# Picking every twelfth column's rows with one-hot products on TensorE in two of five pools

### Which function is being tuned?

```python
def _pool_max(h, edge_src, edge_dst):
    pooled = jax.ops.segment_max(h[edge_src], edge_dst, num_segments=N)
    cnt = jax.ops.segment_sum(jnp.ones((edge_dst.shape[0],), h.dtype), edge_dst, num_segments=N)
    return jnp.where((cnt > 0)[:, None], pooled, jnp.zeros((), h.dtype))
...
h1 = jax.nn.relu(embeddings @ Wp1.T + bp1)
p1 = _pool_max(h1, edge_src, edge_dst)
x = jax.nn.relu(jnp.concatenate([embeddings, p1], axis=1) @ Wm1.T + bm1)
p2 = _pool_max(x, edge_src, edge_dst)
y2 = jax.nn.relu(jnp.concatenate([x, p2], axis=1) @ Wm2.T + bm2)
x = _layernorm(y2 + x, ln2_g, ln2_b)
p3 = _pool_max(x, edge_src, edge_dst)
y3 = jax.nn.relu(jnp.concatenate([x, p3], axis=1) @ Wm3.T + bm3)
x = _layernorm(y3 + x, ln3_g, ln3_b)
```

### Which lines change?

In the second and third max pool the columns 37, 49, ..., 385 (30 of 391) are not gathered. SyncE loads each such column's 128 source nodes, broadcast to all partitions. VectorE compares them with the node numbers, in seven operations of up to four blocks (128x512), into one-hot matrices in a ring of four places. TensorE multiplies each one-hot block (as the stationary operand) by its block of `A` and sums the 25 fp32 products in a PSUM bank, and VectorE's pooling step reads that bank instead of a slot.

```diff
+PICKED = list(range(37, TILES - 5, 12))
+QUADS = -(-BLOCKS // 4)
...
+def picked_in(s):
+
+    return PICKED if s[:2] == ("runs", "max") and s[2] > 1 else []
...
 # GpSimd
+                        if j in picked_in(s):
+                            continue
                         pool.indirect_dma_start(
                             run_slot(k), None, src,
                             bass.IndirectOffsetOnAxis(ap=run_idx[s[1]][:, j:j + 1], axis=0)).then_inc(landed[k], 16)
...
 # SyncE
+                    far = 0
                     for g in range(TURNS):
+                        while far < len(picked_in(s)) and picked_in(s)[far] // 4 - 10 <= g:
+                            if far >= 4:
+                                sp.wait_ge(quad_made, QUADS * (picks_before(n) + far - 3))
+                            sp.dma_start(far_src[:, far % 4, :], picks[far:far + 1, :].to_broadcast([P, P])).then_inc(far_in[far % 4], 16)
+                            far += 1
...
 # TensorE
+                        def pick_rows(c):
+
+                            x = picks_before(n) + c
+                            if c >= 2:
+                                pe.wait_ge(pooled, m * TILES + PICKED[c - 2] + 1)
+                            for g in range(QUADS):
+                                pe.wait_ge(quad_made, QUADS * x + g + 1)
+                                for b in range(4 * g, min(4 * g + 4, BLOCKS)):
+                                    last = nc.tensor.matmul(PS[:, (2, 5)[c % 2], 0:D], quads[:, (QUADS * x + g) % 4, b % 4, :], A[:, b, :],
+                                                            start=(b == 0), stop=(b == BLOCKS - 1))
+                                last.then_inc(picked if g == QUADS - 1 else quad_used, 1)
+
+                        pick_now = 0
                         for i in range(BLOCKS + 1):
+                            while pick_now < len(picked_in(s)) and 4 * (s[2] - 1) * (i - 1) + 3 > PICKED[pick_now] - 12:
+                                pick_rows(pick_now)
+                                pick_now += 1
...
+                        for c in range(pick_now, len(picked_in(s))):
+                            pick_rows(c)
...
 # VectorE
+                    def make_quads():
+
+                        x0 = picks_before(n)
+                        for c in range(len(picked_in(s))):
+                            dve.wait_ge(far_in[c % 4], 16 * (far_before(n, c % 4) + c // 4 + 1))
+                            for g in range(QUADS):
+                                z = QUADS * (x0 + c) + g
+                                if z >= 4:
+                                    if (z - 4) % QUADS == QUADS - 1:
+                                        dve.wait_ge(picked, (z - 4) // QUADS + 1)
+                                    else:
+                                        dve.wait_ge(quad_used, (z - 4) // QUADS * (QUADS - 1) + (z - 4) % QUADS + 1)
+                                size = min(4, BLOCKS - 4 * g)
+                                src = far_src[:, c % 4, :].rearrange("p (o e) -> p o e", o=1).to_broadcast([P, size, P])
+                                at = node_id[:, 4 * g:4 * g + size].rearrange("p (k o) -> p k o", o=1).to_broadcast([P, size, P])
+                                V.tensor_tensor(quads[:, z % 4, 0:size, :], src, at, ALU.is_equal).then_inc(quad_made, 1)
+                                yield
...
-                        dve.wait_ge(landed[k], 16 * (landings(n, k) + j // SLOTS + 1))
+                        if j in picked_in(s):
+                            dve.wait_ge(picked, picks_before(n) + PICKED.index(j) + 1)
+                            fresh = PS[:, (2, 5)[PICKED.index(j) % 2], 0:D]
+                        else:
+                            dve.wait_ge(landed[k], 16 * (landings(n, k) + columns(s, k, j + 1)))
+                            fresh = run_slot(k)
                         if j == 0:
                             dve.sem_inc(pooled, 1)
                         else:
                             dve.wait_ge(pooled, m * TILES + j)
-                            V.scalar_tensor_tensor(run_slot(k), run_slot((j - 1) % SLOTS), run_rst[:, j:j + 1], run_slot(k),
+                            V.scalar_tensor_tensor(run_slot(k), run_slot((j - 1) % SLOTS), run_rst[:, j:j + 1], fresh,
                                                    fade, join).then_inc(pooled, 1)
+                        if j >= 13 and j % 12 in (0, 1, 3, 5, 7, 9, 11):
+                            next(quads_inside, None)
                         if m == 0 or j % 4 == 3:
                             next(work_inside, None)
```

More of the change, by code:

```diff
@@ L95, in made, with gnn_kernel @@
     return {k: v * BLOCKS for k, v in each.items()}
-def gnn_kernel(nc, edges, runs, xN, weights, biases, bias_rows, out, table, table_rel, table_typ, stash, step_rows, prefix):
+def picked_in(s):
+    return PICKED if s[:2] == ("runs", "max") and s[2] > 1 else []
+def gnn_kernel(nc, edges, runs, picks, xN, weights, biases, bias_rows, out, table, table_rel, table_typ, stash, step_rows, prefix):
     PLAN = plan()
@@ L168, in gnn_kernel @@
         run_idx = {n: sb(f"run_{n}", [P, TILES], I32) for n in ("max", "rel", "typ")}
+        node_id = sb("node_id", [P, BLOCKS])
+        far_src = sb("far_src", [P, 4, P], I32)
         run_rst = sb("run_rst", [P, TILES])
@@ L214, in gnn_kernel @@
         first_col = AM[:, 18 * SPAD + 400:18 * SPAD + 402]
+        quads = ring[:].rearrange("p (g k e) -> p g k e", g=4, k=4)
         load_int = ring[:, 0:4 * TILES].bitcast(I32).rearrange("p (a j) -> p a j", a=4)
@@ L325, in gnn_kernel @@
         fix_made = sem("fix_made")
+        far_in = [sem(f"far_in{k}") for k in range(4)]
+        quad_made = sem("quad_made")
+        quad_used = sem("quad_used")
+        picked = sem("picked")
         fixed = sem("fixed")
@@ L375, in tables, with columns, picks_before, far_before @@
             return sum(1 for s in PLAN[:n] if s[0] == "embed" or s[:2] == ("runs", "max") or s[0] == "finish" and s[1] < LAYERS - 1)
-        def columns(k):
-            return len(range(k, TILES, SLOTS)) if k < SLOTS else 0
+        def columns(s, k, upto=TILES):
+            return sum(1 for j in range(k, upto, SLOTS) if j not in picked_in(s)) if k < SLOTS else 0
+        def picks_before(n):
+            return sum(len(picked_in(s)) for s in PLAN[:n])
+        def far_before(n, k):
+            return sum(len(picked_in(s)[k::4]) for s in PLAN[:n])
         def landings(n, k):
             return (before(n, ("attention",)) * len(range(k, STEPS, AHEAD))
-                    + before(n, ("runs",)) * (columns(k) + (1 if k < BLOCKS else 0)))
+                    + sum(columns(s, k) + (1 if k < BLOCKS else 0) for s in PLAN[:n] if s[0] == "runs"))
         def drained(n, q):
@@ L437, in _ @@
             pool.memset(ones_parts[:], 1.0)
+            pool.iota(node_id[:], pattern=[[P, BLOCKS]], base=0, channel_multiplier=1,
+                      allow_small_or_imprecise_dtypes=True)
             pool.tensor_copy(identb[:], ident[:]).then_inc(consts, 1)
@@ L1058, in _ @@
                             if i < BLOCKS:
-                                pe.wait_ge(landed[i], 16 * (landings(n, i) + columns(i) + 1))
+                                pe.wait_ge(landed[i], 16 * (landings(n, i) + columns(s, i) + 1))
                                 if i >= 2:
@@ L1092, in turn_ends @@
                         def turn_ends(b):
-                            pe.wait_ge(landed[b], 16 * (landings(n, b) + columns(b) + 1))
+                            pe.wait_ge(landed[b], 16 * (landings(n, b) + columns(s, b) + 1))
                             if b:
@@ L1623, in inside @@
                                 yield
-                    work_inside = inside()
+                    def make_quads():
[14 more added lines that the diff above has]
+                                yield
+                    work_inside, quads_inside = inside(), make_quads()
                     for j in range(TILES):
                         k = j % SLOTS
-                        dve.wait_ge(landed[k], 16 * (landings(n, k) + j // SLOTS + 1))
+                        if j in picked_in(s):
[4 more added lines that the diff above has]
+                            fresh = run_slot(k)
                         if j == 0:
@@ L1755, in _ @@
                         for b in range(BLOCKS):
-                            dve.wait_ge(landed[b], 16 * (landings(n, b) + columns(b) + 1))
+                            dve.wait_ge(landed[b], 16 * (landings(n, b) + columns(s, b) + 1))
                             dve.wait_ge(mm_out, o0 + BLOCKS)
@@ L1946, in run_rows, with picked_rows @@
     return np.stack([d[1:], d[:-1], *rest]).reshape(5, P, TILES)
+def picked_rows(rows):
+    import numpy as np
+    return np.ascontiguousarray(rows[2][:, PICKED].T)
 def kernel(**inputs):
@@ L1995 @@
     e = put("edges", edge_rows(a["src"], a["dst"]))
-    runs = put("runs", run_rows(a["src"], a["dst"], a["edge_type_2"], a["edge_type_8"]))
```

(4 more changed lines are left out.)

### Where does the old version spend its time?

How to read it: one execution, slowest core, us unless ns; L and a number is a source line. 1 busy time by engine, 2 the same in 40 slices (tenths; PEclk the granted TensorE clock), 3 DMA queues, 4 the chain that set the end, 5 groups by cost and what they waited for, 6 DMA issues and landing times.

```text
span 5134.7 us, 55804 instructions
## 1 busy us (share of the span) xinstructions
PE 2274.7 (44%) x12472; PEld 1570.9 (31%) x12472; DVE 2867.5 (56%) x8608; ACT 1029.4 (20%) x2805; POOL 3262.8 (64%) x3348
## 2 busy tenths in 40 slices
PE   3120340005200577778777787777920006971100
PEld 2020230003100455556555565555720003431000
DVE  7754243335443678887788877888634332124433
ACT  1000100001000243334333353333510003430000
POOL 4767677776777467772777737776057773027776
PEclk6565655556555789999999999999965557985555
DMA  5556566665666433332333323333156663236665
GB/s 181 190 172 220 180 200 205 205 199 171 206 206 205 142 110 106 106 106 76 98 105 106 105 75 100 105 104 99 47 193 205 205 206 101 90 139 205 207 205 188
DMA packets 273899, 780.32 MB, mean 152 GB/s; under 512 B 64561, under 2 KB 95794, under 8 KB 269746
## 3 DMA queue, kind: packets, MB, share of 16 engines
q0 software_dynamic: 159984, 437.08, 30.3%
q1 hardware_dynamic: 113602, 339.68, 16.9%
HBM read 459.57 MB, written 316.93 MB: 151 GB/s over the span
## 4 chain that ended last, share of the span: by engine, by line
PE 29%; DVE 10%; POOL 10%; issue 7%; DMA 6%; ACT 1%; DVEq 1%; POOLq 0%; ACTq 0%; SPq 0%
POOL HC L471 10%; PE PS L1219 9%; PE PS L1211 7%; DVE W L1811 4%; PE PS L1145 3%; DMA HC<-table_typ,run_typ 3%; PE PS L927 3%; DMA HC<-table_rel,run_rel 3%; PE PS L1200 2%; DVE HC L1875 2%; DVE work L1819 1%; DVE score L1819 1%; PE PS L921 1%; PE PS L1107 1%; DVE HC L1634 1%
## 5 line engine op out<-in xcount | busy, mean ns | idle before, releaser
L1634 DVE SCALAR_TENSOR_TENSOR HC<-HC,run_rst 128x256 f32<-128x256 f32 x1950 | 946.7, 485 | 1401.0 <-DMA HC<-table,run_max 738.5
L471 POOL DMA_INDIRECT HC<-table,run_max x1173 | 1159.8, 989 | 461.7 <-issue 314.3
L449 POOL DMA_INDIRECT HC<-table,idx_src x648 | 636.1, 982 | 429.1 <-DMA table<-B 207.0
L1049 PE MATMUL PS<-ident,HC 128*128 128x128 f32 x10 | 3.4, 446 | 1608.6 <-DVE HC L1634 1608.6
L449 POOL DMA_INDIRECT X<-table,idx_src x600 | 579.8, 966 | 184.3 <-issue 131.2
L1875 DVE SCALAR_TENSOR_TENSOR HC<-HC,fcol,PS 128x257 f32 x1248 | 592.6, 475 | 156.6 <-PE PS L1219 137.3
L471 POOL DMA_INDIRECT HC<-table_typ,run_typ x391 | 380.6, 973 | 400.7 <-DMA table_typ<-HC 281.8
L1211 PE MATMUL PS<-AM,work 128*128 x3744 | 633.3, 281 | 0.0
L471 POOL DMA_INDIRECT HC<-table_rel,run_rel x391 | 379.0, 969 | 299.1 <-DMA table_rel<-AM 180.2
L1049 PEld LDWEIGHTS PS<-ident,HC 128*128 128x128 f32 x10 | 1.5, 204 | 1611.6 <-DVE HC L1634 1102.5
L1211 PEld LDWEIGHTS PS<-AM,work 128*128 128x128 bf16 x3744 | 373.2, 100 | 171.6 <-issue 5.0
(11 more groups left out here) (254 smaller groups left out, 3878.9 us busy)
## 6 DMA issues: line engine op xcount, KB each, us to landing
prefix<-HC SPq DMA_DIRECT2D x485, 512.0 KB, 3.2
table_typ<-HC SPq DMA_DIRECT2D x19, 1024.0 KB, 3.8
HC<-table,run_max POOLq DMA_INDIRECT x1173, 2.8
HC<-table,idx_src POOLq DMA_INDIRECT x648, 2.8
table<-AM SPq DMA_DIRECT2D x15, 640.0 KB, 3.8
table<-B SPq DMA_DIRECT2D x15, 640.0 KB, 3.4
X<-table,idx_src POOLq DMA_INDIRECT x600, 2.8
table_rel<-AM SPq DMA_DIRECT2D x10, 640.0 KB, 4.4
```

The lines of the kernel that those rows point to most:

```text
L449: pool.indirect_dma_start(held(t)[:, 0:D], None, table, bass.IndirectOffsetOnAxis(ap=idx_src[:, t:t + 1], axis=0)).then_inc(landed[t % AHE ...
L471: pool.indirect_dma_start(run_slot(k), None, src, bass.IndirectOffsetOnAxis(ap=run_idx[s[1]][:, j:j + 1], axis=0)).then_inc(landed[k], 16)
L1634: V.scalar_tensor_tensor(run_slot(k), run_slot((j - 1) % SLOTS), run_rst[:, j:j + 1], run_slot(k), fade, join).then_inc(pooled, 1)
```

### What were the times without the change?

| | |
|---|---|
| median of three runs | 5124.53 us |
| the profiled execution | 5136.45 us, span 5134.7 us |
| busy share: GpSimd, VectorE, TensorE, ScalarE | 64%, 56%, 44%, 20% |
| mean granted TensorE clock | 0.73 of full speed |
| gathers of the three max pools (L471) | 1173 |
| gathers of a max pool, first to last start | 52.3 to 1709.8 us, three pools |

### What happened to the run time?

Change in run time: -0.59%.

The kernel after takes 5096.4 us (median of four runs, 5090.0 to 5100.3), the kernel before 5124.9 us beside it. The ratio is 0.9941, 95% interval 0.9926 to 0.9957: 28.5 us faster. The forecast was 5060 us, 64.5 us faster. The profiled execution of the kernel before took 5136.45 us, 11.5 above this median, so stretches of the two traces need not differ by 28.5 us in sum.

What follows compares the result with a forecast made beforehand. The prediction took GpSimd's gathers to set the pace in the second and third pool: 5124.5 - 76 (60 gathers dropped) + 12 (VectorE holding GpSimd or the chain, warming up, crowded first columns) = 5060 us, range 5042 to 5125 us.

Steps and rivals of the forecast that it cites:

- The pace and the sum: Second and third pool: GpSimd's gathers, 1.271 us each, set the pace; dropping 30 in each pool saves 76 us.
- the 12 us taken off: Allowance of about 12 us against the saving, for VectorE sometimes holding GpSimd or the chain, warming up and crowded first columns.
- TensorE's time for a pick: 25 fp32 products per picked column: 9.5 us at full clock or 19.9 us at low, against 14.0 us per twelve columns.
- The clock: In the two pools, TensorE's clock rises from 0.50 after the first one or two picks and stays up.
- The path to 5400 us: Rival: TensorE stays at 1.2 GHz, a pick takes 19.9 us, VectorE waits, about 5400 us; slower by over 0.2%: 0.16.
- VectorE's load: In the pools, compares (about 4.3 us), pooling steps (5.8 us) and other operations keep VectorE busy 11 to 12 of 14.0 us.

### Why was the prediction right in sign and wrong in size?

**The pace and the sum.** The forecast read GpSimd's gathers, one every 1.271 us in the two pools, as what sets their end, and took the 60 that are dropped as 76 us. That part holds: with the compares' node numbers moved to PSUM, and nothing else changed, the two pools took 919 us from first to last gather against 993 before, a gain of 74 us, and the kernel 5053.7 us against 5123.5.

**The step that failed: the 12 us taken off for VectorE holding GpSimd or the chain, for the warming up of TensorE's clock and for crowded first columns.** The term measured 44 us: the two pools gained 32 of the 76. And it came another way. The forecast took a gather to cost GpSimd the same whatever VectorE does. GpSimd's waits on VectorE's semaphores shrank (14.6 to 7.0 us in the third pool). What grew is the gather itself: one that begins while a VectorE instruction with two SBUF inputs is under way is lengthened by what is left of that instruction less about 0.13 us. 197 of 722 gathers began under a compare and lost 45.5 us, and 32 more under other tensor_tensor instructions lost 1.2; the mean went from 969 to 1030 ns. This is the main cause of the gain being 28.5 us and not 70: the same compares with one input in PSUM, as long and as many, made the kernel 43 us faster (5096.4 to 5053.7 us), and the compares added alone to the kernel before made it 42 us slower (5123.5 to 5165.5). What the forecast had named was small: with the compares' node numbers in PSUM the two pools fell only about 2 us short of the 76.

The Trainium skill's page "SBUF — State Buffer" (Who interferes with whom) says that a VectorE instruction with two SBUF inputs takes its second input through the read interface that it shares with GpSimd, and so contends with a GpSimd instruction that reads SBUF. The runs agree: the gathers that began under a tensor_tensor lost 46.7 us in sum where the compares had two SBUF inputs, and 0.1 us where they had one. The same section infers that `tensor_tensor` does not stall the issue of a DMA from GpSimd, since that needs the write interface. For the indirect gathers of this kernel the measurement decides otherwise: up to 0.53 us on one gather. Which read of the gather is held (that of its index column would fit) was not tested.

It could have been read from the profile before: 171 gathers of the second and third pool began under a pooling step of VectorE, which has two SBUF inputs, and lost 15.7 us, and the longest took 1209 ns against a median of 949. Another 29 began under the addition of a bias that reads one of its inputs from PSUM, and none of them was lengthened by more than 1 ns.

**TensorE's time for a pick.** The forecast put a pick (the 25 products of one column that is not gathered) at 25 times 379 ns, 9.5 us. The trace counts 3000 records for 1500 products: an fp32 product is two records, which overlap and follow each other every 0.22 us, so a pick takes about 11 us (50 records in a row took 11.06 us). It still fits the 14.0 us of twelve columns, and the products cost the gathers next to nothing: with nearly all compares left out and every product kept, the gather took 973 ns on average, 969 in the kernel before. So this wrong step did not change the outcome.

**The clock.** That TensorE's clock would rise after the first pick or two and stay up was right inside each pool: 0.50 before, then in the second pool 0.90 from 670 to 680 us, the first products having started at 669.7, and 1.00 from there to 1100 us. Between the two pools it fell back, to 0.54 from 1200 to 1215 us, and in the third pool it was 0.97 from 1230 to 1600 us. The path to 5400 us, on a TensorE that stays at 1.2 GHz, was not taken.

**VectorE's load.** The forecast had VectorE busy 11 to 12 us of each 14, over 80%; it was 64 to 67% busy (241 of 380 us and 248 of 370), and its load as such did not set the pace: at 67 to 69%, with the compares' node numbers in PSUM, the gathers again came 1.27 us apart.

### What carries over to other kernels?

Where GpSimd's indirect DMAs set the pace, price each instruction that is added to VectorE by what it reads, not only by how long it is: with two SBUF inputs it lengthens most of the gathers that begin under it by most of its remaining time; with one of them in PSUM the compares of this kernel did not. Compare the mean and maximum of the gathers with their median: a mean above the median with unchanged semaphore waits points to it, and the timeline shows whether the long ones begin under such an instruction. And read a product's cost from how closely its records follow each other in the timeline, not from the mean of one record times a count.

### What did the runs show of the hardware?

- An indirect gather of 128 rows holds GpSimd for 949 ns (median), up to 1480 ns if it begins while a 0.68 us compare with two SBUF inputs runs.
- The same compare takes 685 ns with both inputs in SBUF and 681 ns with one in PSUM, so moving the operand cost VectorE nothing.
- In the kernel before, gathers that began within 0.1 us after a pooling step's start were not lengthened (54, at most +9 ns); those that began later in it, with more than 0.13 us of it left, were. Of the 54, 21 began 0.05 to 0.1 us after the start, and their steps took 508 to 552 ns against a median of 484. In the kernel after, seven gathers began in the first 25 ns of a compare and were not lengthened; those compares took 726 to 747 ns against 684. So in these VectorE's instruction is the one that takes longer; what decides between the two is open.
- TensorE at 86 to 88% busy beside the gathers hardly changed them: their mean was 972 ns with one input of the compares in PSUM and 973 ns with nearly all compares left out, against 969 in the kernel before with TensorE at 6 to 10%.
